# Copying the triples of a factorised interaction network: whole rows of 32 columns for the third piece, own pairs in five half-filled slots

### Which function is being tuned?

```python
e = jnp.stack([tbl_f[ids[:, f]] for f in range(26)], axis=1)      # 2048 x 26 x 32
x1 = einsum('bik,bjk,hij->bhk', e, e, W1) + b1                    # 128 maps
x2 = einsum('bik,bjk,hij->bhk', x1, e, W2) + b2                   # 128 maps
z = concatenate([x1, x2], axis=1).sum(-1)                         # 2048 x 256
h = relu(concatenate([z, dense_ctx], axis=1) @ W_top1 + b_top1)   # 512
h = relu(h @ W_top2 + b_top2)                                     # 256
y = h @ W_top3                                                    # 2048 x 1
```

### What does the change do?

The third piece (64 rows) is copied as one run of all its 32 columns per parity of samples, where it was four copies, two of them of 32 rows and three columns. In the first piece, five columns of the own pairs and the five of the lone products are copied as one run of ten, where they were three copies. The own pairs, which filled three slots as blocks of 32 rows, now take five slots, half of each filled by piece one and half by piece three. So `z2_part` has 31 products instead of 29. A turned copy of the own weights in the setup falls away. Five products of `z2_part` are placed elsewhere between the groups, and `pick_rows` of the tile after next goes ahead of `top2`. The ids of the setup now lie in `prod[0]`.

```diff
-C_ONE, C_B = HALF, HALF + 1
-C_LONE = FIELDS + 1
-COLS = C_LONE + NLONE
+C_LONE = HALF
+C_ONE = C_LONE + NLONE
+C_B = C_ONE + 1
+COLS = C_B + HALF
...
-N_PIECES = 2 * HALF + OWN_SLOTS
+N_PIECES = 2 * HALF + OWNS
...
-        ids_i = sb("ids_i", [TILES, HOTS * P], i32)
-        ids_h = sb("ids_h", [TILES, HOTS * P], f16)
...
+        ids_mem = prod[0][0:TILES, :, :].rearrange("p r c -> p (r c)")
...
             def first_two_out(t, g):
...
-                        (0, BLOCK, 2 * BLOCK, S_OWN, own, OWN_SLOTS),
-                        (0, BLOCK, 3 * BLOCK, S_OWN, own + OWN_SLOTS, OWN_SLOTS),
-                        (BLOCK, BLOCK, BLOCK, S_E, C_LONE, NLONE)]:
+                        (0, PIECE, PIECE, S_OWN, U0, OWNS + NLONE)]:
...
             def third_out(t, h):
...
                 for odd in range(2):
-                    samples, first = slice(h * HR + odd, (h + 1) * HR, 2), odd * PIECE
-                    for row, rows, at, s0, c0, count in [
-                            (0, PIECE, 0, S_1, 0, HALF + 1),
-                            (kept, BLOCK, 0, S_OWN, own, OWN_SLOTS),
-                            (kept, BLOCK, BLOCK, S_OWN, own + OWN_SLOTS, OWN_SLOTS),
-                            (0, BLOCK, 0, S_E, C_B, HALF + NLONE)]:
-                        last = copy_triples(t, 1, first + row, rows, at, s0, c0, count, samples)
+                    samples = slice(h * HR + odd, (h + 1) * HR, 2)
+                    last = copy_triples(t, 1, odd * PIECE, PIECE, 0, S_1, 0, COLS, samples)
...
-            act.wait_ge(s_fold, 4)
-            copy(cb_own_turned.rearrange("p (s i c) -> p s i c", s=OWN_SLOTS, c=BLOCK), cb_own_blocks
-                 ).then_inc(s_own_turned, 1)
...
+                z2_part(s - 1, 0, 3)
                 triples(s, 1)
                 if s == 2:
                     pick_rows(3, 1)
                 top1(s - 2)
-                z2_part(s - 1, 0, 13)
+                z2_part(s - 1, 3, 13)
                 triples(s, 2)
-                top2(s - 2)
                 if s + 2 < TILES:
                     pick_rows(s + 2, 0)
+                top2(s - 2)
+                z2_part(s - 1, 13, 15)
                 triples(s, 3)
                 top3(s - 2)
-                z2_part(s - 1, 13, N_PIECES)
+                z2_part(s - 1, 15, N_PIECES)
                 z1_part(s - 1)
```

More of the change, by code:

```diff
@@ L65 @@
 PAIRS = 3 * PIECE
-C_ONE, C_B = HALF, HALF + 1
-C_LONE = FIELDS + 1
-COLS = C_LONE + NLONE
+C_LONE = HALF
+C_ONE = C_LONE + NLONE
+C_B = C_ONE + 1
+COLS = C_B + HALF
 AT_HALF = [0, C_B]
[L76 to L82, removed]
-N_PIECES = 2 * HALF + OWN_SLOTS
+S_0, S_1 = 0, HALF + 1
+OWNS = HALF - U0
+S_OWN = S_1 + COLS - OWNS
+NSLOT = S_1 + COLS + NLONE
+S_E = S_1 + C_B
+S_LONE = [S_1 + C_LONE, S_1 + COLS]
+SLOT_ONE = [S_0, S_1 + C_ONE]
+N_PIECES = 2 * HALF + OWNS
 SUM_ORDER = [*range(0, HALF), *range(2 * HALF, N_PIECES), *range(HALF, 2 * HALF)]
-MOVED_FROM = HALF + OWN_SLOTS
+MOVED_FROM = HALF + OWNS
+KEPT_ROWS = [KEPT_AT[1], PIECE + KEPT_AT[0]]
 TERMS_W = [(b - a) * (HALF - (b - a)) for a, b in GROUP_OF]
@@ L212, in build @@
         row_no = sb("row_no", [HOT_P, HOT_CHUNKS])
-        ids_i = sb("ids_i", [TILES, HOTS * P], i32)
-        ids_h = sb("ids_h", [TILES, HOTS * P], f16)
         ids_b = [sb(f"ids_b{p}", [P, 2, IDS_ROW + 2], f16) for p in range(2)]
-        cb_own = sb("cb_own", [P, 2, OWN_BLOCKS, BLOCK])
+        cb_own = sb("cb_own", [P, OWNS, P])
         uv_mem = sb("uv_mem", [P, 2 * (HALF - U0) * max(TERMS[2:])])
+        ids_mem = prod[0][0:TILES, :, :].rearrange("p r c -> p (r c)")
+        ids_i = ids_mem[:, 0:HOTS * P].bitcast(i32)
+        ids_h = ids_mem[:, HOTS * P:HOTS * P + HOTS * P // 2].bitcast(f16)
         cb_all = late[:, 0:2 * HALF * P].rearrange("p (n d c) -> p n d c", n=2, d=HALF)
-        cb_own_blocks = cb_own[:, :, :, :].rearrange("p n (i s) c -> p s (n i) c", s=OWN_SLOTS)
         wpack_all = gathered[:, 2:5, :].rearrange("p b f -> p (b f)")[:, 0:WPACK_ALL]
@@ L250, in build @@
         ids_0 = cw[:, :, :].rearrange("p s h -> p (s h)")[:, 2 * U0 * STRIPE:2 * U0 * STRIPE + HOTS * P].bitcast(i32)
-        cb_own_turned = uv_mem[:, 0:OWN_SLOTS * P]
         fold_uv = uv_mem[:, :].rearrange("p (n x c) -> p n x c", n=2, x=HALF - U0)
@@ L296, in build @@
         s_fold = sem("s_fold")
-        s_own_turned = sem("s_own_turned")
         s_cw_ps, s_cw_ev = sem("s_cw_ps"), sem("s_cw_ev")
@@ L327, in build @@
         pieces = [(cb_all[:, n, d, :], (S_0 + 1, S_1)[n] + d) for n in range(2) for d in range(HALF)]
-        pieces += [(cb_own_turned[:, i * P:(i + 1) * P], S_OWN + i) for i in range(OWN_SLOTS)]
+        pieces += [(cb_own[:, i, :], S_OWN + i) for i in range(OWNS)]
         CW_TURNS = [range(c, min(c + 4, N_PIECES)) for c in range(0, N_PIECES, 4)]
@@ L373, in move_gx @@
                          (tt[p][PIECE:ONE_B_ROWS, SLOT_ONE[1], :], tt[p][E_AT:PIECE, S_0 + 1:S_0 + 1 + HALF, :]),
-                         (gx[p][E_LOW * HALF:GX_ROWS, :], tt[p][ONE_X:ONE_X + 1, S_E + HALF:S_E + HALF + NLONE, :])]
+                         (gx[p][E_LOW * HALF:GX_ROWS, :], tt[p][ONE_X:ONE_X + 1, S_LONE[0]:S_LONE[0] + NLONE, :])]
                 (low, low_rows, _), (high, high_rows, _) = lone_rows()
                 moved += [(tt[p][low_rows[0]:low_rows[1], S_1 + low[0]:S_1 + low[1], :],
-                           tt[p][0:E_LOW, S_E + HALF:S_E + HALF + NLONE, :]),
+                           tt[p][0:E_LOW, S_LONE[0]:S_LONE[0] + NLONE, :]),
                           (tt[p][high_rows[0]:high_rows[1], S_1 + high[0]:S_1 + high[1], :],
-                           tt[p][E_AT:PIECE, S_E:S_E + NLONE, :])]
+                           tt[p][PIECE + E_AT:P, S_LONE[1]:S_LONE[1] + NLONE, :])]
                 for to, of in moved:
@@ L444, in _ @@
             nc.vector.memset(cb_all[:, 1, :, 0:V_AT[1]], 0.0)
-            nc.vector.memset(cb_own[:, :, :, :], 0.0).then_inc(s_own0, 1)
+            nc.vector.memset(cb_own[:, :, :], 0.0).then_inc(s_own0, 1)
             for q in range(QUADS):
@@ L550, in fold_kept @@
                 for n in range(2):
-                    kept = KEPT_AT[1 - n] % BLOCK
+                    kept = KEPT_ROWS[n]
                     term = fold_own(*xs, at, at + (ys[1] - ys[0]) * (HALF - U0))[:, n, :, :].rearrange(
@@ L554, in fold_kept @@
                             "p x y d -> p d x y" if second else "p x y d -> p d y x")
-                    o = cb_own[:, n, OWN_FIRST:, kept:kept + KL].rearrange("p d (y x) -> p d y x", x=L0 - K0)
+                    o = cb_own[:, :, kept:kept + KL].rearrange("p d (y x) -> p d y x", x=L0 - K0)
                     nc.vector.tensor_tensor(o, o, term, ALU.add)
@@ L561, in fold_kept @@
                         term = fold_own(K0, U0, TERMS[0] - (HALF - V0), TERMS[0])[:, n, :, :].rearrange("p x d -> p d x")
-                    o = cb_own[:, n, OWN_FIRST + V0 - U0:, kept + KL:kept + KEPT]
+                    o = cb_own[:, V0 - U0:, kept + KL:kept + KEPT]
                     last = nc.vector.tensor_tensor(o, o, term, ALU.add)
@@ L596, in lone_products @@
                 nc.vector.tensor_tensor(
-                    e[:, :, C_LONE:COLS], e[:, :, C_B + LONE_COLS[0]:C_B + LONE_COLS[1]],
+                    e[:, :, C_LONE:C_ONE], e[:, :, C_B + LONE_COLS[0]:C_B + LONE_COLS[1]],
                     e[:, :, C_B + LONE:C_B + HALF].broadcast_to([P, DIM, NLONE]), ALU.mult).then_inc(et_done, 1)
@@ L643, in _ @@
             dve.wait_ge(s_dn_ps, len(DENSE_TURNS))
+            dve.wait_ge(s_ids_d, 16)
             for h in range(2):
@@ L759, in _ @@
                     at = spec + TERMS[g]
-                    row = KEPT_AT[n] % BLOCK
-                    copy(cb_own[:, 1 - n, OWN_FIRST + q - U0, row:row + kept], bank[:, at:at + kept])
+                    row = KEPT_ROWS[1 - n]
+                    copy(cb_own[:, q - U0, row:row + kept], bank[:, at:at + kept])
                 copy(fold_own(q, q + 1, 0, TERMS[g])[:, 1 - n, :, :].rearrange("p x c -> p (x c)"),
@@ L788, in first_two_out @@
                 samples = slice(g * GR, (g + 1) * GR)
-                own = U0 - OWN_FIRST
                 for row, rows, at, s0, c0, count in [
                         (0, P, 0, S_0, C_ONE, HALF + 1), (PIECE, PIECE, PIECE, S_1, 0, HALF),
-                        (0, BLOCK, 2 * BLOCK, S_OWN, own, OWN_SLOTS),
-                        (0, BLOCK, 3 * BLOCK, S_OWN, own + OWN_SLOTS, OWN_SLOTS),
-                        (BLOCK, BLOCK, BLOCK, S_E, C_LONE, NLONE)]:
+                        (0, PIECE, PIECE, S_OWN, U0, OWNS + NLONE)]:
                     last = copy_triples(t, 0, row, rows, at, s0, c0, count, samples)
@@ L801, in third_out @@
                 act.wait_ge(t_done[1], PARTS_OF[1] * t + h + 1)
-                own = C_B + U0 - OWN_FIRST
-                kept = KEPT_AT[1] // BLOCK * BLOCK
                 for odd in range(2):
-                    samples, first = slice(h * HR + odd, (h + 1) * HR, 2), odd * PIECE
-                    for row, rows, at, s0, c0, count in [
```

(9 more changed lines are left out.)

### Where does the old version spend its time?

The page is one execution under the profiler, slowest core; times in us unless marked ns, Lnnn a source line. Parts: engine busy times, 40 slices in busy tenths (PEclk is TensorE's granted clock), DMA queues, the critical chain, the costliest instruction groups (busy, mean ns, idle before and its releaser), DMA issues.

```text
span 479.9 us, 21441 instructions
## 1 busy us (share of the span) xinstructions
PE 400.4 (83%) x9121; PEld 369.8 (77%) x9121; DVE 341.4 (71%) x1514; ACT 330.8 (69%) x868; POOL 300.8 (63%) x295
## 2 busy tenths in 40 slices
PE   3974645597989899998989898989898999987987
PEld 2543635596979798888888897989797989886886
DVE  7868899777977777777786777677767786964000
ACT  2763554745868777777878686868586878797843
POOL 5877887777777777777777777777777750000000
PEclk9997575797999999999999999999999999999999
DMA  8701000142011111211121212121212110000000
GB/s 312 274 12 15 14 9 14 25 147 47 16 34 30 26 38 24 41 21 42 17 47 17 48 15 49 18 47 16 48 16 36 27 25 3 14 3 13 3 12 1
DMA packets 18975, 19.38 MB, mean 40 GB/s; under 512 B 5744, under 2 KB 17504, under 8 KB 18752
## 3 DMA queue, kind: packets, MB, share of 16 engines
q1 hardware_dynamic: 8928, 11.81, 8.4%
q0 software_dynamic: 9216, 4.74, 7.2%
q10 hardware_dynamic: 736, 1.47, 1.0%
HBM read 16.00 MB, written 0.04 MB: 33 GB/s over the span
## 4 chain that ended last, share of the span: by engine, by line
PE 44%; ACT 34%; issue 10%; DVE 6%; POOL 4%; DMA 1%; another core or an unknown queue 1%; ACTq 0%; DVEq 0%
ACT tt L734 32%; PE ps_t L933 23%; PE ps_s L950 9%; PE ps L1001 6%; POOL gathered L420 4%; PE ps_z L967 3%; DVE prod L623 2%; DVE prod L629 2%; DVE one_hot L434 1%; DVE et L583 1%; DMA idx_all<-in_idx 1%; DMA gathered<-in_tbl,idx_all 1%; PE ps L991 0%; ACT w2t L773 0%
## 5 line engine op out<-in xcount | busy, mean ns | idle before, releaser
L420 POOL DMA_INDIRECT gathered<-in_tbl,idx_all x288 | 300.0, 1042 | 90.4 <-issue 87.5
L734 ACT ACTIVATE tt<-ps_t 32x96 f32<-32x96 f32 (+5 forms) x592 | 237.2, 401 | 108.2 <-PE ps_t L933 96.7
L967 PE MATMUL ps_z<-tt,cw 128*128 128x128 f32 x928 | 111.0, 277 | 1.5 <-ACT late L825 1.5
L967 PEld LDWEIGHTS ps_z<-tt,cw 128*128 128x128 f32 x928 | 106.3, 192 | 5.1 <-issue 5.0
L623 DVE TENSOR_TENSOR prod<-et,ps_e 128x16 f32<-128x16 f32 (+3 forms) x832 | 94.9, 197 | 0.0
L933 PE MATMUL ps_t<-bd,prod 64*64 64x64 f32 x3072 | 61.7, 233 | 26.8 <-ACT tt L734 14.5
L629 DVE TENSOR_TENSOR prod<-et,ps_e 128x256 f32<-128x256 f32 (+4 forms) x224 | 80.9, 421 | 1.1
L933 PE MATMUL ps_t<-w2t,prod 64*64 64x64 f32 x3072 | 59.4, 227 | 26.5 <-ACT tt L734 15.3
L933 PEld LDWEIGHTS ps_t<-bd,prod 64*64 64x64 f32 x3072 | 56.5, 146 | 32.2 <-issue 19.1
L933 PEld LDWEIGHTS ps_t<-w2t,prod 64*64 64x64 f32 x3072 | 54.2, 140 | 31.8 <-issue 14.6
L571 DVE TENSOR_REDUCE gathered<-ps_s 128x128 f32<-128x384 f32 x32 | 17.9, 558 | 80.4 <-PE ps_s L950 75.5
(11 more groups left out here) (114 smaller groups left out, 286.1 us busy)
## 6 DMA issues: line engine op xcount, KB each, us to landing
gathered<-in_tbl,idx_all POOLq DMA_INDIRECT x288, 2.7
ids_b<-hot_ids SPq DMA_DIRECT2D x14, 256.0 KB
w2t<-in_w2t SPq DMA_DIRECT2D x2, 832.0 KB, 12.0
tt<-in_hot SPq DMA_DIRECT2D x1, 1280.0 KB, 12.4
late<-in_wt ACTq DMA_DIRECT2D x2, 512.0 KB
late<-tt SPq DMA_DIRECT2D x16, 58.5 KB
gathered<-in_wa SPq DMA_DIRECT2D x1, 842.0 KB, 6.0
tt<-in_wb SPq DMA_DIRECT2D x1, 842.0 KB, 8.0
```

What stands on the lines that cost most here:

```text
L420: pool.indirect_dma_start(out=gathered[:, b, f * DIM:(f + 1) * DIM], out_offset=None, in_=tables[f], in_offset=bass.IndirectOffsetOnAxis(a ...
L734: return nc.scalar.activation(dst, src, ACT.Copy)
L967: nc.tensor.matmul(z2_ps, cw[:, c, :], tt[p][:, pieces[c][1], :], start=(i == 0), stop=(i == N_PIECES - 1))
```

### How fast was the old version?

| | before |
|---|---|
| median of 3 runs | 482.32 us |
| the profiled execution: its own time | 481.69 us |
| the profiled execution: its span | 479.9 us |
| TensorE matmul busy | 400.4 us (83%) |
| VectorE busy | 341.4 us (71%) |
| ScalarE busy | 330.8 us (69%) |
| GpSimd busy | 300.8 us (63%) |
| chain of waits: TensorE, ScalarE | 44%, 34% |

### Did it help?

The edit saved 3.9% of the run time.

| | before | after |
|---|---|---|
| median | 481.54 us (4 runs, 478.75 to 482.68) | 463.37 us (4 runs, 459.88 to 467.03) |
| ratio, after to before | | 0.961, 95% interval 0.952 to 0.969 |
| the profiled execution: its own time, its span | 481.69, 479.9 us | 461.72, 459.9 us |
| TensorE matmul busy | 400.4 us (83%) | 408.1 us (89%) |
| ScalarE busy | 330.8 us (69%) | 266.9 us (58%) |

The account below looks back on a forecast made before the run. TensorE was taken to set the loop's pace, held up by ScalarE's copies: 1.75 less 0.48 us a tile, about 17.8 us over 14 steps, plus perhaps 0.5 us in the last tile, gave 464 us, between 459 and 471.

Parts of the forecast that it names:

- What bounded the loop: Steady loop over tiles: TensorE sets the pace and waits for ScalarE's copies to empty the bank, about 1.75 us a tile.
- The sizes of the copies: ScalarE's merged copies: about 430 ns for 320 elements, about 1.09 us for the third piece's 1,024 elements.
- Why they got shorter: ScalarE's longest run ahead of a group: summed durations of merged copies, at about 0.85 ns an element, fall about 1.8 us.
- The two added products: Second layer on TensorE: two more products a tile take 0.48 us, all on TensorE's path.
- The moved products: TensorE between groups of triples: the moved products fill what the short runs of copies leave; no size given.
- The sum: Loop over tiles: 1.75 less 0.48 gives 1.27 us gained a tile, about 17.8 us over 14 steps.
- The setup: Before the loop: the changes to the setup were taken as nothing.
- The last step: Last tile: its shorter copies give perhaps another 0.5 us.
- The way to the other side: Loop: VectorE's products or gathers release TensorE instead, 0.48 us stays in each step, about 489 us; chance of slower 0.04.

### Why the prediction came out right

The prediction was 464 us (459 to 471), the result 463.37 us.

**What bounded the loop: right.** It said that TensorE, between its four groups of triples a tile (products of pairs with fields, whose sums stand in PSUM), waits for ScalarE to copy the banks out, 1.75 us a tile. That wait was 20.9 us between 130 and 430 us before and 0.8 us after. The main cause of the 3.9% is that the run of copies which TensorE has to wait for became short enough, 3.81 us for 5.57 us, to be over while TensorE does the other work that it has behind a tile's second and fourth group, 4.6 and 5.0 us of it (236.97 to 241.54 and 248.85 to 253.82 us in the trace after). With everything of the change kept, but the copies cut so that they again change between 64 and 32 rows (a run of 5.25 us), the kernel took 485.84 us, as slow as before, and the wait was back at 17.8 us in 280 us, for 19.3 us before. With the copies alone and TensorE's order of before it took 466.39 us.

**The sizes of the copies: right.** Forecast were 430 ns and 1.09 us, measured 428 ns and 1,136 ns, and a run 1.76 us shorter, for 1.8.

**Why they got shorter: right as a sum, with one way not seen.** The prediction counted durations, so fixed costs of many small copies. The durations of the run add up to 3.76 us after for 5.42 us before, which is 1.66 of the 1.76 us by which the run got shorter; the rest is fewer hand-overs between copies. No two of the five copies overlap. What the prediction did not see is that the number of copies need not have fallen. ScalarE starts a copy 0.09 to 0.14 us before the end of the one ahead, if both start at the same rows; where the starting row changes, it starts 11 to 26 ns behind it. With thirteen copies that keep to 64 rows the run took 4.18 us though the durations add up to 5.0 us, and that kernel took 458.32 us. Of these 1.39 us less than before, 0.99 us is overlap (durations less run: -0.15 us before, 0.84 us there) and 0.40 us is less to copy (durations of 5.42 and 5.02 us, as 13 columns fewer are gone through: where both halves of a column's 64 rows were wanted, they had been copied apart). From there to the five copies the durations fall by another 1.26 us and the overlap is lost again, which leaves 0.37 us (4.18 to 3.81 us).

**The two added products: right.** 0.48 us a tile was forecast. The kernel after with two products left out went from tile to tile in 0.55 us less (23.76 us for 24.31, the mean of ten tiles), made the last step in 0.45 us less, and took 457.72 us.

**The moved products: right as a help, and no more.** The prediction let them fill what the short runs leave. Moved alone, with the old copies, they made the kernel slower (491.69 us, ratio 1.015), since they took work from behind the long runs; behind the new copies they are worth some 2 to 3 us (ratios 0.961 with and 0.966 without), which the intervals do not separate from nothing.

**The sum: three terms missed, partly against one another.** The loop was to give 17.8 us in 14 steps (1.27 us each) and gave 16.1: 1.4 us in the first, 0.92 us a step in ten tiles of the middle, and 1.8 us in each of the last three. What is missing in the middle is no wait for ScalarE but stalls of TensorE inside a tile's first group of triples, up to 3.9 us for a group that takes 1.56 us undisturbed. They are not in the last tiles. The triples, waits ahead of them not counted, took 7.14 us a tile before and take 7.67 us after. Each tile has five small transfers between slots within SBUF, issued at that moment; with these issued 2.8 us later against the group, the stalls shifted to the second group and the kernel took 454.01 us, so the transfers, or the moment of their issue, have to do with it. The setup was taken as nothing and gave 4.4 us before tile 0's sum is out. It is mostly the copies again: four whole runs, for tiles 0 and 1, stand ahead of it, besides a turned copy of weights of 0.5 us that fell away. With the new setup but the 32-row copies that moment was at 111.82 us, as before (111.70), for 107.33 us. The last step, forecast to gain 0.5 us, lost 0.5 us: the added products stand there as well. That the time came within 1 us of the forecast is thus in part luck: without the 4.4 us it would have been some 468 us, still inside the range.

**The way to the other side** did not come: neither the gathers nor VectorE's products took over as what TensorE waits for in the loop.

On the overlap the Trainium skill, "ScalarE: Activation LUTs", section "What ACT_TABLE_LOAD costs", says that back-to-back ACTIVATEs overlap by about 93 ns. The traces agree for copies with the same starting rows (0.09 to 0.14 us) and differ for the others, where there was none. For VectorE, "VectorE: DVE Perf Modes" of the Trainium skill, section "Two Vector instructions with no wait between them", has the rule that an instruction whose input or output starts in another group of 32 partitions begins only when those ahead have finished; ScalarE's copies here behave in the same way.

### What carries over to other kernels?

Add up the durations of a run of instructions and compare with the run's own length in the timeline: where they don't differ, the instructions don't overlap, and keeping to the same starting rows can be worth nearly as much as making fewer of them (here 5.57 us became 4.18 us with thirteen copies, and 3.81 us with five). A copy pays only as far as TensorE has no other work behind it, so compare the run with that work before moving jobs about; the same order of jobs was a loss with the long copies and harmless with the short ones. Once a wait is gone, look inside the groups themselves for what had been hidden or is newly exposed.

### What did the runs show of the hardware?

- Two copies by ScalarE from PSUM to SBUF, one behind the other, overlap by 0.10 to 0.12 us in the median (0.09 to 0.14 us in all such pairs between PSUM banks and slots in two of the kernels) if both source and target start at the same rows. It is the start and not the count that matters: a copy of 32 rows began 0.11 us before the end of one of 64 rows with the same start. With another starting row of the source, or of the target alone (the blocks of 32 rows in the kernel before), the next began 11 to 13 ns after the end, and 24 to 26 ns where it also followed a semaphore.
- TensorE's matmuls of 64 rows, one every 16 ns (96 in 1.56 us), broke off for 0.13 to 0.56 us at a time with no wait that the profile shows, while or shortly after SyncE issued five transfers within SBUF (2.5 to 58.5 KB each); in the first groups from 375.8 us on they are absent. Later transfers shifted the place; the mechanism is not shown. The trace has 72 fetches of instructions of 16 KB each beside them. The Trainium skill, "Runtime: NRT & Kernel Launch", section "Instruction fetch mechanics", has the same blocks of 16 KiB, 256 instructions, and calls their cost mostly hidden. The trace speaks against fetches as the whole cause: of 28 breaks inside groups of triples between 130 and 410 us, only 8 have a fetch in flight, while all 28 have packets of the queue that carries SyncE's transfers in flight, as have 24% of the other moments in these groups. With the transfers issued later it is 9 and 18 of 21.
- The kernel with thirteen copies of 64 rows, its run 0.37 us longer than the kernel after, had a shorter period, 23.59 for 24.31 us. The difference lies in the picks and the triples (3.42 and 7.35 us a tile for 3.80 and 7.67), so where the stalls are. Why it has fewer of them was not tried.
